# Expert coefficients fetched by indirect transfers instead of through TensorE, other PSUM banks, another order of the first batch, and sums of squares of two token tiles in one stationary block

## The chip, the cores and the metric

The kernel runs on one core of a Trainium2 chip. The metric is the device time of one execution in microseconds (us). A core has TensorE (matrix products; its weight loads are shown apart as PEld), VectorE (DVE), ScalarE (ACT), GpSimd (POOL) and SyncE (SP), which run side by side and wait for one another on semaphores. TensorE writes its results to eight PSUM banks of 128 x 512 float32.

## The reference

```python
xn = layernorm(x)                                    # x: 4 x 512 x 256
# recurrence
i, f, g = xn @ Wi.T, xn @ Wf.T, xn @ Wg.T
gate = sigmoid(f);  v = silu(i) * (1 - gate)
o = scan(gate, v)                                    # o[t] = gate[t] * o[t-1] + v[t]
o = o * rsqrt(mean(o * o) + EPS) * gnorm_w * g * sigmoid(g)
rec = o @ Wo.T
# experts: 128, the best 4 of each token; each is a mix of K = 8 basis functions of 128 channels
probs = softmax(xn @ w_router);  topk_p, topk_idx = top_k(probs, 4)
topk_w = topk_p / (sum(topk_p) + EPS)
basis = silu(xn @ w_gate) * (xn @ w_up)              # tokens x 8 x 128
mix = p / (sum(p) + EPS), p = amplitudes[..., 0]**2 + amplitudes[..., 1]**2     # 128 x 8
ffn = sum over e of topk_w[e] * expert_scale[idx[e]] * (sum over k of mix[idx[e], k] * basis[k]) @ w_down
shared = (silu(xn @ shared_w_gate) * (xn @ shared_w_up)) @ shared_w_down
out = x + rec + ffn + shared
```

For one token, the four chosen experts come down to 8 numbers (coef): the sum over the four of share times row of the 128 x 8 table mixw (mix times expert_scale).

## The kernel before

The four batches b of 512 tokens follow one another; a batch has NT = 4 token tiles j of 128 tokens, and channels in DC = 2 halves d. Every engine has its own program, an order written out by hand, with semaphores between them; nothing is reordered by a scheduler. All large products are three matmuls of a high and a low part (hi x hi, hi x lo, lo x hi), 128 x 512 for the channels and the units, 128 x 256 for the output.

TensorE does, in a batch b > 0: `recurrence` (forget, input, output gate for both d, 36 matmuls), `chosen_transpose`, `shared` gate and up (24 matmuls, with `coef_sums` between them), `unit(b, 0, 0)` and `unit(b, 0, 1)` (12 matmuls each: token tile j, half u of the 8 basis functions, into gate_ps[u] and up_ps[u]), `square_sums`, `unit(b, 1, 0)`, `mix_transpose(b, 0)`, `unit(b, 1, 1)`, `project_channels` and `project_mixed` of tile 0, and so on to tile 3. After `unit(b, 2, 0)` it transposes the normalised rows of the next batch (`transposes(b + 1)`), and before the last output tile it does the next batch's `router`.

The coefficients come as follows before the change. ScalarE copies the router's result to `logits`; VectorE finds the eight largest (`find`) and replaces the four largest by a mark (`mark`); ScalarE takes the exponentials (`exps`); `choose` keeps them where the mark stands (`chosen`, 128 tokens x 128 experts for each tile). TensorE transposes `chosen` (four 128 x 128 transposes), ScalarE copies the result (`take_chosenT`), TensorE multiplies it by mixw (`coef_sums`, four products with 9 columns), and VectorE divides (`coefs`). `mix(b, j, u)` on VectorE is the product act x up_ps (`basis_mul`, L598) and four multiply-adds with coef (L610, L613).

The sums of squares: ScalarE squares the state (`square`), the two halves d are added (`sumsq`, on VectorE in batch 0, on GpSimd later), and `square_sums` multiplies four blocks of 128 tokens by a column of ones. `mean_square` (L618) on VectorE takes the sums, and stands behind `mix(b, 0, 1)` there; TensorE waits for it before `mix_transpose(b, 0)`, since both use the bank aux. GpSimd goes on from it: rpow, rscale, then `normalise(b + 1)` (rstd and four xn tiles, L290). In batches after the first, GpSimd makes the low parts gated_lo and sha_l too (L294).

In batch 0 the inputs and weights are loaded while work goes on. rou_lo and down_lo are made by negating the rounded weights and adding the exact ones by an accumulating transfer from GpSimd's queue (`rou_rest`, L305; L319). At the start TensorE does transposes of the identity (`warm_up`, 18 + 6 + 5, and `BRIDGE` 6) until the first rows are there.

Of the kernel before, what the change touches and what calls it, by code (L numbers as in the profile page):

```python
# [19 lines left out]
P = 128  # L20


def layer_kernel(nc, x, router_w, rec_w, shared_w, routed_w, down_w, gnorm, amps, escale, out):
    fp32 = mybir.dt.float32
    fp32r = mybir.dt.float32r
    ALU = mybir.AluOpType
# [14 lines left out]
    LW = NE + NQ - TOPK  # L41
    PAD = -3.0e38
    MARK = 3.0e38
    LN_EPS, RMS_EPS, FFN_EPS = 1e-5, 1e-5, 1e-8
    WARM_UP = (18, 6, 5)
# [4 lines left out]
    with ctx:  # L50
# [30 lines left out]
        mixw = sb("mixw", [P, NK + 1])  # L81
        ones = sb("ones", [P, 1])
# [12 lines left out]
        logits = sb("logits", [P, NT, LW])  # L95
        marked = sb("marked", [P, NT, LW])
        top8 = sb("top8", [P, NT, NQ])
        keys = sb("keys", [P, NT, NQ])
# [3 lines left out]
        chosen = sb("chosen", [P, NT, NE])  # L102
        chosenT = sb("chosenT", [P, T])
# [8 lines left out]
        state2 = sb("state2", [P, DC, T])  # L112
        gs = sb("gs", [P, DC, T])
        sumsq = state2[:, 0]
        gated = decay
# [40 lines left out]
        consts_ready = sem("consts_ready")  # L156
# [3 lines left out]
        rechi_ready = sem("rechi_ready")  # L160
# [19 lines left out]
        keys_ready = sem("keys_ready")  # L180
        negmax_ready = sem("negmax_ready")
        marked_ready = sem("marked_ready")
        exp_ready = sem("exp_ready")
        chosen_ready = sem("chosen_ready")
        chosenps_ready = sem("chosenps_ready")
        chosenT_ready = sem("chosenT_ready")
        coefps_ready = sem("coefps_ready")
# [11 lines left out]
        state2_ready = sem("state2_ready")  # L199
        gs_ready = sem("gs_ready")  # L200
# [27 lines left out]
        MIX = NK * NT  # L228
        PJ = NT + 1

        forget_ps = [[wide[1], wide[0]]] + [[wide[1], wide[0]]] * LAST
        input_ps = [[gate_ps[0], gate_ps[1]]] + [[wide[1], wide[1]]] * LAST
        outgate_ps = [[up_ps[0], up_ps[1]]] + [[wide[0], wide[0]]] * LAST
        shgate_ps = [[wide[1], wide[0]]] + [[wide[1], wide[1]]] * LAST
        shup_ps = [[proj, wide[1]]] + [[wide[0], wide[0]]] * LAST
# [3 lines left out]
        def moments_at(b, h):  # L239
            return h + 1 if b == 0 else 2 + b  # L240

# [16 lines left out]
        def _(sp):  # L258
            sp.dma_start(x_sb[0][:, 0:HT], x_v[0][:, 0:HT]).then_inc(x_half_loaded, 16)
            sp.dma_start(rec_st[:, 0], rec_w[0]).then_inc(rec_loaded[0], 16)  # L260
            sp.dma_start(x_sb[0][:, HT:], x_v[0][:, HT:]).then_inc(x_loaded[0], 16)
            for w in range(1, 3):
                sp.dma_start(rec_st[:, w], rec_w[w]).then_inc(rec_loaded[w], 16)
            sp.dma_start(sha_st[:], shared_w).then_inc(sha_loaded, 16)
            sp.dma_start(x_sb[1][:], x_v[1]).then_inc(x_loaded[1], 16)
            for b in range(NB):
# [10 lines left out]
        def _(pool):  # L277
# [15 lines left out]
            def low_part(lo, whole, hi, done):  # L293
# [26 lines left out]
            for b in range(NB):  # L320
# [13 lines left out]
                if b < LAST:  # L334
                    normalise(b + 1)
# [678 lines left out]
```

## Time and profile before

| | |
|---|---|
| median of 3 runs | 211.11 us (210.96 to 211.45) |
| the profiled execution: its time | 211.86 us |
| the profiled execution: its span | 210.1 us |
| PE, PEld busy | 97%, 83% of the span |
| DVE, ACT, POOL busy | 70%, 43%, 25% |
| granted TensorE clock | 1.00 |

The span is what the profiler sees of the engines' work; the execution's time has 1.76 us around it. A busy TensorE row overlaps the next one, since matmuls are pipelined: the distance from one start to the next is the price, not the duration.

### The profile page before, as it was taken

The page shows a single profiled execution, that of the slowest core. Times are in us where ns is not written, and L with a number is a line of the kernel's source. Part 1 is how long each engine was busy: PE and PEld are TensorE (multiplying, and loading weights), DVE is VectorE, ACT ScalarE, POOL GpSimd, SP SyncE. Part 2 cuts the span into 40 slices and gives each one's busy share as a digit, 9 for nine tenths or more (in the row PEclk, how much of TensorE's full clock was granted, in tenths as well). Part 3 has the DMA queues.
Part 4 walks back from the last instruction along what each step waited for, and adds up shares of the span by engine and source line. Part 5 has one row for each costly group of instructions (what it writes and reads, how often), then busy time and mean ns, then how long its engine had stood idle before and what let it go on. Part 6 is the DMA issues. An engine that isn't in the chain of part 4 may idle for free.

```text
span 210.1 us, 3141 instructions
## 1 busy us (share of the span) xinstructions
PE 203.5 (97%) x1127; PEld 174.7 (83%) x1127; DVE 148.0 (70%) x394; ACT 90.2 (43%) x175; POOL 52.6 (25%) x57
## 2 busy tenths in 40 slices
PE   7899999989999999999999999999999999999994
PEld 7799878768898788888898788888889788888883
DVE  2686887988675948687677666687778573766764
ACT  2578891224239562215219754123326773221120
POOL 1712310590000074490000056192000029020000
PEclk9999999999999999999999999999999999999999
DMA  4999976000000020000001030000001000000001
GB/s 124 385 409 218 166 113 114 3 18 7 27 28 25 16 86 3 0 0 25 28 0 50 0 100 5 0 2 25 18 10 48 2 0 3 3 0 25 3 25 50
DMA packets 7041, 11.36 MB, mean 54 GB/s; under 512 B 1009, under 2 KB 5233, under 8 KB 7025
## 3 DMA queue, kind: packets, MB, share of 16 engines
q0 software_dynamic: 1440, 5.51, 11.3%
q1 hardware_dynamic: 5008, 5.51, 7.7%
q10 hardware_dynamic: 576, 0.14, 0.3%
q8 instruction: 9, 0.15, 0.3%
q14 instruction: 8, 0.06, 0.1%
HBM read 9.05 MB, written 2.10 MB: 53 GB/s over the span
## 4 chain that ended last, share of the span: by engine, by line
PE 81%; DVE 8%; DMA 7%; issue 1%; ACT 1%; SPq 0%; POOL 0%; DVEq 0%
PE wide L747 20%; PE gate_ps L825 20%; PE up_ps L825 19%; PE proj L754 9%; DMA rou_lo<-routed_w 4%; DMA x_sb<-x 3%; PE wide L770 3%; PE up_ps L754 2%; DVE mixed L613 2%; PE wide L762 1%; PE aux L840 1%; PE aux L848 1%; PE gate_ps L754 1%; DVE basis L598 1%; DVE bn L492 1%
## 5 line engine op out<-in xcount | busy, mean ns | idle before, releaser
L409 ACT ACTIVATE act<-gate_ps 128x512 f32<-128x512 f32 x32 | 19.1, 598 | 77.6 <-PE gate_ps L825 77.6
L613 DVE SCALAR_TENSOR_TENSOR mixed<-basis,coef,mixed 128x128 f32<-128x128 f32 x112 | 40.4, 361 | 4.0
L598 DVE TENSOR_TENSOR basis<-act,up_ps 128x512 f32<-128x512 f32 x32 | 22.0, 687 | 25.5 <-ACT act L409 25.5
L825 PE MATMUL gate_ps<-rou_hi,xT_hi 128*128 128x512 f32 x64 | 26.7, 417 | 0.2 <-DMA rou_lo<-routed_w 0.2
L825 PE MATMUL gate_ps<-rou_hi,xT_lo 128*128 128x512 f32 x64 | 25.3, 396 | 0.0
L825 PE MATMUL up_ps<-rou_hi,xT_hi 128*128 128x512 f32 x64 | 25.3, 395 | 0.0
L825 PE MATMUL up_ps<-rou_hi,xT_lo 128*128 128x512 f32 x64 | 25.3, 395 | 0.0
L825 PE MATMUL up_ps<-rou_lo,xT_hi 128*128 128x512 f32 x64 | 25.2, 394 | 0.0
L825 PE MATMUL gate_ps<-rou_lo,xT_hi 128*128 128x512 f32 x64 | 25.1, 393 | 0.0
L323 POOL TENSOR_TENSOR state<-state 128x512 f32<-128x512 f32 x3 | 3.8, 1272 | 85.1 <-ACT state L387 85.1
L747 PE MATMUL wide<-xT_hi,rec_hi 128*128 128x512 f32 (+1 forms) x40 | 15.6, 390 | 0.0
L290 POOL TENSOR_SCALAR xn<-x_sb,mv,rstd 128x256 f32<-128x256 f32 x12 | 15.3, 1282 | 0.6 <-POOL rstd L287 0.6
L747 PE MATMUL wide<-xT_hi,rec_lo 128*128 128x512 f32 (+1 forms) x40 | 15.4, 384 | 0.0
L747 PE MATMUL wide<-xT_lo,rec_hi 128*128 128x512 f32 (+1 forms) x40 | 15.3, 383 | 0.0
L825 PEld LDWEIGHTS gate_ps<-rou_hi,xT_hi 128*128 128x128 f32 x64 | 12.1, 189 | 3.1 <-issue 0.6
L825 PEld LDWEIGHTS gate_ps<-rou_hi,xT_lo 128*128 128x128 f32 x64 | 12.1, 189 | 2.8
L825 PEld LDWEIGHTS up_ps<-rou_hi,xT_lo 128*128 128x128 f32 x64 | 12.0, 188 | 2.9
L825 PEld LDWEIGHTS up_ps<-rou_hi,xT_hi 128*128 128x128 f32 x64 | 12.0, 188 | 2.8
L825 PEld LDWEIGHTS up_ps<-rou_lo,xT_hi 128*128 128x128 f32 x64 | 12.1, 188 | 2.7
L825 PEld LDWEIGHTS gate_ps<-rou_lo,xT_hi 128*128 128x128 f32 x64 | 12.1, 189 | 1.6
L747 PE MATMUL wide<-xT_hi,sha_hi 128*128 128x512 f32 x30 | 12.5, 415 | 0.0
L747 PE MATMUL wide<-xT_hi,sha_lo 128*128 128x512 f32 x30 | 11.8, 395 | 0.0
(189 smaller groups left out, 461.3 us busy)
## 6 DMA issues: line engine op xcount, KB each, us to landing
rou_hi<-routed_w POOLq DMA_DIRECT2D x4, 512.0 KB, 8.4
rou_lo<-routed_w POOLq DMA_DIRECT2D x4, 512.0 KB, 7.0
out<-out_sb SPq DMA_DIRECT2D x16, 128.0 KB, 1.7
x_sb<-x SPq DMA_DIRECT2D x3, 512.0 KB, 3.5
rec_st<-rec_w SPq DMA_DIRECT2D x3, 256.0 KB, 6.6
down_hi<-down_w POOLq DMA_DIRECT2D x1, 640.0 KB, 8.6
down_lo<-down_w POOLq DMA_DIRECT2D x1, 640.0 KB, 6.2
x_sb<-x SPq DMA_DIRECT2D x2, 256.0 KB, 4.6
```

The costliest lines, as they stand in the source:

```text
L290: nc.gpsimd.tensor_scalar(xn[:, j], x_sb[b % 2][:, j], mv[:, j, 0:1], rstd[:, j:j + 1], ALU.subtract, ALU.mult).then_inc(xn_ready, 1)
L323: nc.gpsimd.tensor_tensor(sumsq, state2[:, 0], state2[:, 1], ALU.add).then_inc(sumsq_ready, 1)
L409: nc.scalar.activation(act[u][:], gate_ps[u][:], ACT.Silu).then_inc(act_ready[u], 1)
L492: nc.vector.bn_stats(bn[:, j], x_sb[b % 2][:, j]).then_inc(bn_ready, 1)
L598: nc.vector.tensor_tensor(basis[u][:], act[u][:], up_ps[u][:], ALU.mult).then_inc(basis_ready[u], 1)
L613: nc.vector.scalar_tensor_tensor(m[:], basis[u][:, k * P:(k + 1) * P], c, m[:], ALU.mult, ALU.add).then_inc(mix_steps, 1)
L747: last = nc.tensor.matmul(ps, a, c, start=(n == 0), stop=(n == len(terms) - 1))
L754: last = nc.tensor.matmul(ps, a, c, start=(start and n == 0), stop=(stop and n == len(terms) - 1))
L762: last = nc.tensor.transpose(xt_ps[b][h][:, c:c + P], xn[:, HT * h + t, k * P:(k + 1) * P], ident[:])
L770: last = nc.tensor.matmul(router_ps[b][:, j * NE:(j + 1) * NE], xT[:, k, j * P:(j + 1) * P], router_sb[:, k], start=(k == 0), stop=(k == K ...
L825: last = nc.tensor.matmul(ps[:], part[:, k, s], r[:, w, k], start=(k == 0 and n == 0 and r is rou_hi), stop=(k == KC - 1 and n == 1 and r ...
L840: last = nc.tensor.matmul(aux[:, j * 16:j * 16 + NK + 1], chosenT[:, j * P:(j + 1) * P], mixw[:], start=True, stop=True)
```

## The change

In words:

- **Coefficients.** `mark`, `choose`, `chosen_transpose`, `take_chosenT` and `coef_sums` go. VectorE finds the places of the eight largest (`rank`, max_index) and the differences of the four best logits to the largest; ScalarE takes 4 exponentials a token more (`top_exps`); VectorE makes the four shares (`shares`). SP stores mixw once to a table in HBM. For each tile GpSimd issues four indirect transfers (`pick`), each of which fetches for each of the 128 tokens one row of 8 numbers of the table, and VectorE multiplies and adds (`coefs(b, j)`, two operations a tile).
- **Sums of squares.** ScalarE writes the squares so that tokens of the first half of the batch lie on partitions 0 to 63 and those of the second half on 64 to 127 (four operations of 64 x 256 for each d in place of one of 128 x 512). VectorE adds with three operations of 128 x 256 (also in the later batches, where GpSimd did it). `square_sums` then has two stationary blocks instead of four, each times two columns (`sides`).
- **Banks.** In the later batches the first input and output gate and the shared products with d = 0 go to gate_ps[1] and up_ps[1].
- **GpSimd to VectorE.** gated_lo and sha_l of the later batches move to VectorE. GpSimd now has the 16 picks of a batch in their place, ahead of its wait for the mean square.
- **First batch.** The second half of x is loaded ahead of the first recurrence weight; rec_high(0) moves to VectorE; the router comes after the forget gate; rou_lo 2 and 3 are negated ahead of `find`; down_lo is made ahead of the exponentials; warm-up 16 + 4 + 2; the statistics of batch 1 are split and placed around `mix(0, 0, 0)`; mixed_low(0, 0) comes ahead of shared_low.

```diff
-    WARM_UP = (18, 6, 5)
+    WARM_UP = (16, 4, 2)
...
-        input_ps = [[gate_ps[0], gate_ps[1]]] + [[wide[1], wide[1]]] * LAST
-        outgate_ps = [[up_ps[0], up_ps[1]]] + [[wide[0], wide[0]]] * LAST
+        input_ps = [[gate_ps[0], gate_ps[1]]] + [[gate_ps[1], wide[1]]] * LAST
+        outgate_ps = [[up_ps[0], up_ps[1]]] + [[up_ps[1], wide[0]]] * LAST
...
+            def pick(b, j):
+                pool.wait_ge(rank_ready, b * NT + j + 1)
+                for e in range(TOPK):
+                    nc.gpsimd.indirect_dma_start(picked[:, j, e], None, table,
+                                                 bass.IndirectOffsetOnAxis(rank8[:, j, e:e + 1], 0)).then_inc(picked_loaded[j], 16)
...
             def square(b, d):
                 sc.wait_ge(state_ready, b * DC + d + 1)
-                nc.scalar.activation(state2[:, d], state[:, d], ACT.Square).then_inc(state2_ready, 1)
+                for h in range(2):
+                    for r in range(2):
+                        nc.scalar.activation(state2[h * 64:h * 64 + 64, 2 * d + r], state[r * 64:r * 64 + 64, d, tokens(h)],
+                                             ACT.Square).then_inc(state2_ready, 1)
...
+            def rank(b):
                 for j in range(NT):
-                    nc.vector.match_replace(marked[:, j], keys[:, j], logits[:, j], MARK).then_inc(marked_ready, 1)
+                    nc.vector.max_index(rank8[:, j], top8[:, j], logits[:, j]).then_inc(rank_ready, 1)
+                nc.vector.tensor_tensor(shifted[:], top8[:, :, 0:TOPK], top8[:, :, 0:1].to_broadcast([P, NT, TOPK]),
+                                        ALU.subtract).then_inc(shifted_ready, 1)
...
+            def coefs(b, j):
+                dve.wait_ge(picked_loaded[j], 16 * TOPK * (b + 1))
+                dve.wait_ge(share_ready, b + 1)
+                nc.vector.tensor_tensor(weighed[:, j], picked[:, j],
+                                        share[:, j].rearrange("p (e o) -> p e o", o=1).to_broadcast([P, TOPK, NK]),
+                                        ALU.mult).then_inc(weighed_ready, 1)
+                dve.wait_ge(weighed_ready, coefs_at(b, j + 1))
+                nc.vector.reduce_sum(coef[:, j], weighed[:, j].rearrange("p e k -> p k e"), axis=AX.X).then_inc(coef_ready, 1)
...
             def square_sums(b):
-                pe.wait_ge(coef_ready, b + 1)
+                if b == 0:
+                    pe.wait_ge(sides_ready, 3)
+                pe.wait_ge(logits_ready, b + 1)
                 pe.wait_ge(sumsq_ready, b + 1)
-                for j in range(NT):
-                    last = nc.tensor.matmul(aux[:, j:j + 1], sumsq[:, j * P:(j + 1) * P], ones[:], start=True, stop=True)
+                for j in range(HT):
+                    last = nc.tensor.matmul(aux[:, 2 * j:2 * j + 2], sumsq[:, j * P:(j + 1) * P], sides[:], start=True,
+                                            stop=True)
...
                 else:
...
                     recur(b, 0)
-                    choose(b)
                     gate(b, 0)
                     recur(b, 1)
                     gate(b, 1)
                     shared_mul(b, 0)
-                    coefs(b)
+                    shares(b)
+                    gated_low(b, 0)
+                    gated_low(b, 1)
                     shared_mul(b, 1)
+                    sum_squares(b)
+                    coefs(b, 0)
```

**VectorE, batch 1, from the product of the shared expert to the mean square.** Before (names: sha_act is the shared product, bn, mv and vareps the statistics of batch 2):

```order
L581 TENSOR_TENSOR sha_act<-sha_act,wide 128x512
L586 SCALAR_TENSOR_TENSOR den<-expsum,aux 128x4
L589 RECIPROCAL deninv<-den 128x4
L591 TENSOR_TENSOR coef<-aux,deninv 128x32
L581 TENSOR_TENSOR sha_act<-sha_act,wide 128x512
L492 BN_STATS bn<-x_sb 128x6 x4
L497 BN_AGGR mv<-bn 128x2 x4
L499 TENSOR_SCALAR vareps<-mv 128x4
L598 TENSOR_TENSOR basis<-act,up_ps 128x512
```

Now, the same place:

```order
L598 TENSOR_TENSOR sha_act<-sha_act,up_ps 128x512
L602 TENSOR_REDUCE topsum<-topexp 128x4
L605 SCALAR_TENSOR_TENSOR den<-expsum,topsum 128x4
L607 RECIPROCAL deninv<-den 128x4
L609 TENSOR_TENSOR share<-topexp,deninv 128x16
L587 TENSOR_TENSOR gated_lo<-decay,gated_hi 128x512 x2
L598 TENSOR_TENSOR sha_act<-sha_act,wide 128x512
L581 TENSOR_TENSOR state<-state 128x256 x2
L583 TENSOR_TENSOR state<-state 128x256
L615 TENSOR_TENSOR weighed<-picked,share 128x32
L619 TENSOR_REDUCE coef<-weighed 128x8
L508 BN_STATS bn<-x_sb 128x6 x4
```

Two low parts, three additions and the coefficients of tile 0 have come in between the two shared products and the statistics; the statistics and basis follow as before.

**GpSimd, from the end of batch 0's loads to the middle of batch 1.** Before (state is the sum of squares):

```order
L305 DMA rou_lo<-routed_w 128x1024 x4
L319 DMA down_lo<-down_w 128x1280
L331 TENSOR_TENSOR rpow<-meansq,neghalf 128x4
L333 TENSOR_SCALAR rscale<-rpow 128x4
L287 TENSOR_TENSOR rstd<-vareps,neghalf 128x4
L290 TENSOR_SCALAR xn<-x_sb,mv,rstd 128x256 x4
L323 TENSOR_TENSOR state<-state 128x512
L294 TENSOR_TENSOR gated_lo<-decay,gated_hi 128x512 x2
L294 TENSOR_TENSOR sha_l<-sha_act,sha_h 128x512 x2
L331 TENSOR_TENSOR rpow<-meansq,neghalf 128x4
```

Now:

```order
L319 DMA rou_lo<-routed_w 128x1024 x4
L312 DMA picked<-mix_table,rank 128x8 x4
L335 DMA down_lo<-down_w 128x1280
L312 DMA picked<-mix_table,rank 128x8 x8
L340 TENSOR_TENSOR rpow<-meansq,neghalf 128x4
L342 TENSOR_SCALAR rscale<-rpow 128x4
L298 TENSOR_TENSOR rstd<-vareps,neghalf 128x4
L301 TENSOR_SCALAR xn<-x_sb,mv,rstd 128x256 x4
L312 DMA picked<-mix_table,rank 128x8 x20
L340 TENSOR_TENSOR rpow<-meansq,neghalf 128x4
```

The indirect transfers stand where the five large operations stood, four of them also ahead of down_lo, and eight ahead of the first rpow.

## Rows read from the trace of the kernel before

**Rows 1.** The page's first part: busy time, share of the span, instructions.

```profile
PE 203.5 (97%) x1127; PEld 174.7 (83%) x1127; DVE 148.0 (70%) x394; ACT 90.2 (43%) x175; POOL 52.6 (25%) x57
```

**Rows 2.** The longest waits of PE but the start: total us, times, longest.

```profile
PE proj L754 <- DVE mixedT_lo L622: 1.4, 1, 1.4
```

**Rows 3.** The chain that ended last: start us, us, the 36 recurrence matmuls of batch 1.

```profile
63.17 8.44 PE wide L747 x36
```

**Rows 4.** Timeline of PE in batch 1: start us, us, engine, line, operation.

```profile
71.21 0.40 PE L747 MATMUL wide<-xT_hi,rec_lo 128*128 128x512 f32 x1
...
72.12 0.39 PE L747 MATMUL wide<-xT_lo,sha_hi 128*128 128x512 f32 x1
...
74.44 0.39 PE L747 MATMUL wide<-xT_hi,sha_lo 128*128 128x512 f32 x1
...
75.81 0.40 PE L747 MATMUL wide<-xT_lo,sha_hi 128*128 128x512 f32 x1
...
83.75 0.39 PE L825 MATMUL up_ps<-rou_lo,xT_hi 128*128 128x512 f32 x1
83.97 0.95 PE L848 MATMUL aux<-ones,state 128*128 128x1 f32 x8
...
85.10 0.39 PE L825 MATMUL gate_ps<-rou_lo,xT_hi 128*128 128x512 f32 x1
```

**Rows 5.** Timeline of all engines in batch 1, in brackets the idle time before.

```profile
78.58 0.69 DVE L581 TENSOR_TENSOR sha_act<-sha_act,wide 128x512 f32<-128x512 f32 x1 [1.50 <-PE wide L747]
79.18 1.40 DVE L492 BATCH_NORM_STATS2 bn<-x_sb 128x6 f32<-128x256 f32 x4
...
81.61 0.69 DVE L598 TENSOR_TENSOR basis<-act,up_ps 128x512 f32<-128x512 f32 x1 [0.28 <-ACT act L409]
...
86.56 0.15 DVE L618 TENSOR_SCALAR meansq<-aux 128x4 f32<-128x4 f32 x1
86.80 1.03 POOL L331 TENSOR_TENSOR rpow<-meansq,neghalf 128x4 f32<-128x4 f32 x1 [5.50 <-DVE meansq L618]
...
87.66 0.27 PE L853 MATMUL aux<-ident,mixed 128*128 128x128 f32 x1
...
95.21 1.03 PE L762 MATMUL wide<-ident,xn 128*128 128x128 f32 x8
```

**Rows 6.** Groups by line: busy us, mean ns of one, idle before.

```profile
L290 POOL TENSOR_SCALAR xn<-x_sb,mv,rstd 128x256 f32<-128x256 f32 x12 | 15.3, 1282 | 0.6 <-POOL rstd L287 0.6
L370 ACT ACTIVATE expd<-logits,negmax 128x128 f32<-128x128 f32 x16 | 6.2, 392 | 0.5 <-DVE negmax L531 0.3
L387 ACT ACTIVATE state<-state 128x512 f32<-128x512 f32 x8 | 5.0, 632 | 6.7 <-DVE state L549 6.7
L564 DVE TENSOR_TENSOR gated_lo<-decay,gated_hi 128x512 fp32r<-128x512 f32 x2 | 1.3, 680 | 0.0
L591 DVE TENSOR_TENSOR coef<-aux,deninv 128x32 f32<-128x32 f32 x4 | 0.8, 191 | 0.1
```

**Rows 7.** One tile's instructions: duration ns min/median/max, first and last start.

```profile
L305 POOL DMA_DIRECT2D rou_lo<-routed_w x4: 846/884/1117, 15.1 to 22.4; - x4
```

**Rows 8.** Issues of transfers: size, us from issue to landing.

```profile
down_hi<-down_w POOLq DMA_DIRECT2D x1, 640.0 KB, 8.6
```

**Rows 9.** Timeline of batch 0.

```profile
10.26 0.60 POOL L311 DMA_DIRECT2D down_hi<-down_w  x1
...
20.03 1.28 ACT L379 ACT_TABLE_LOAD   x1
...
28.25 1.26 ACT L444 ACTIVATE down_lo<-down_hi 128x1280 fp32r<-128x1280 f32 x1
...
36.00 0.15 DVE L618 TENSOR_SCALAR meansq<-aux 128x4 f32<-128x4 f32 x1
...
37.10 0.27 PE L853 MATMUL aux<-ident,mixed 128*128 128x128 f32 x1
```

**Rows 10.** VectorE in one stretch of batch 0: stretch us, its length, busy (instructions).

```profile
22.03:36.00 13.97, 11.29 (x23) 1.00 0.77 133
```

More of the change, by code:

```diff
@@ L80, in layer_kernel @@
         escaled = sb("escaled", [P, 1])
-        mixw = sb("mixw", [P, NK + 1])
-        ones = sb("ones", [P, 1])
+        mixw = sb("mixw", [P, NK])
+        table = nc.dram_tensor("mix_table", [NE, NK], fp32, kind="Internal").ap()
+        sides = sb("sides", [P, 2])
         neghalf = sb("neghalf", [P, NT])
@@ L159, in layer_kernel @@
         waited_apart = sem("waited_apart")
-        rechi_ready = sem("rechi_ready")
+        rechi_ready = [sem(f"rechi_ready{w}") for w in range(3)]
         reclo_ready = sem("reclo_ready")
@@ L259, in _ @@
             sp.dma_start(x_sb[0][:, 0:HT], x_v[0][:, 0:HT]).then_inc(x_half_loaded, 16)
[L260 removed]
             sp.dma_start(x_sb[0][:, HT:], x_v[0][:, HT:]).then_inc(x_loaded[0], 16)
[L262 removed]
+            for w in range(3):
                 sp.dma_start(rec_st[:, w], rec_w[w]).then_inc(rec_loaded[w], 16)
@@ L335, in _ @@
                     normalise(b + 1)
+                    if b == 0:
+                        pick(0, 3)
+                    for j in range(NT):
+                        pick(b + 1, j)
         @block.scalar
@@ L437, in _ @@
                         shared_act(0, d)
-                    take_chosenT(0)
                     for d in range(DC):
                         square(0, d)
+                    unit_act(0, 0, 0)
                     for d in range(DC):
                         gated_high(0, d)
-                    sc.wait_ge(downhi_loaded, 16)
-                    nc.scalar.activation(down_lo[:], down_hi[:].bitcast(fp32), ACT.Copy, scale=-1.0).then_inc(downneg_ready, 1)
+                    unit_act(0, 0, 1)
+                    for d in range(DC):
+                        shared_high(0, d)
                 else:
@@ L691, in _ @@
                     sum_squares(0)
+                    tile_stats(1, slice(0, HT))
                 else:
+                    for d in range(DC):
+                        decays(b, d)
                     recur(b, 0)
-                    choose(b)
                     gate(b, 0)
@@ L708, in _ @@
                         gated_low(0, d)
-                    for d in range(DC):
-                        shared_low(0, d)
-                    stats(1)
+                    mixed_low(0, 0)
+                for d in range(DC):
+                    shared_low(b, d)
+                coefs(b, 1)
                 mix(b, 1, 0)
-                mixed_low(b, 0)
+                if b > 0:
+                    mixed_low(b, 0)
                 mix(b, 1, 1)
@@ L716, in _ @@
                 finish(b, 0)
+                coefs(b, 2)
                 mix(b, 2, 0)
@@ L724, in _ @@
                 finish(b, 1)
+                coefs(b, 3)
                 mix(b, 3, 0)
```

269 lines of the change are left out of this document (131 added, 138 removed).

## The prediction

> **What bounds the kernel now.** I read the page first, then the list of who waited for whom, then the chain that ended last, and then the timelines of one later batch and of the first. The page shows TensorE busy for 97% of the span [rows 1]: the reader is to see that no other engine can be the bound of the whole. The waits say that it hardly stands still after the start; the longest is 1.4 us in batch 0, where it waits for the low part of the first transposed mix [rows 2]. So what TensorE issues is the time, at the distance from one start to the next: 8.44 us for 36 matmuls of 512 columns, 0.234 us each [rows 3]. But this is true only as long as what it waits for is ahead of it. The timeline of batch 1 shows how far ahead: VectorE begins the first product of the mix at 81.61 after 0.28 us of idleness and has the mean square at 86.56, and TensorE comes for it at 87.66 [rows 5]. That is one microsecond of lead, and the change takes more than that from TensorE and adds work to VectorE in that stretch. The whole argument is about this place.
>
> **What TensorE no longer does.** From the start at 71.21 to the one at 72.12 there are two ordinary matmuls, 0.47 us, and the four transposes of chosen: 0.91 - 0.47 = 0.44 us [rows 4]. From 74.44 to 75.81: 1.37 - 0.47 = 0.90 us for coef_sums. From 83.75 to 85.10: 0.88 us for square_sums, which is eight records for four products (each float32 product has two). Half of its stationary blocks goes, and since one or nine columns cost the same here (0.88 against 0.90), two columns are no dearer than one: four of the records go, 0.1 us each, 0.40 us. Together 0.44 + 0.90 + 0.40 = 1.74 us a batch, 6.96 us for four. If everything else stayed hidden, this would be the gain.
>
> **What VectorE gets, batches 1 to 3.** I count from T, the start of the recurrence (63.17 in batch 1 [rows 3]). TensorE's first gates are ready at the same distance as before. The first shared up product ends 48 matmuls after T, at T + 11.25; its ScalarE partner is later: silu of the last gate is done at about T + 9.0, then come four squares of 64 x 256, then gated_hi, then sha_act. A 128 x 512 square takes 0.63 us [rows 6]. The small form is not in the trace: it can't be under a quarter of that, 0.16, nor over the whole, 0.63; two neighbours are 128 x 128 at 0.39 and 128 x 512 at 0.63, and with the overlap of neighbouring instructions I take 0.34, so 1.35 for four. With twice 0.55 to 0.6 for the next two, VectorE can begin the first shared product at T + 11.5. Then it has, without a pause:
> two shared products 1.2 (0.60 from 78.58 to 79.18 [rows 5]); four small dependent operations for the shares, 0.19 each by the coef row [rows 6], 0.8; two gated_low, 0.68 by its row, 0.6 from start to start, 1.2; three adds of 256 columns, none in the trace, between a small operation (0.19) and gated_low (0.68), I take 0.4, so 1.2; the two operations of coefs 0.5 with the wait between them; the statistics, 81.61 - 79.18 - 0.28 = 2.15. Sum 7.05: the mix begins at T + 18.55. Before, it began at 81.61 - 63.17 = T + 18.44. From there to the mean square were 4.95 us [rows 5]; since two units are 12 x 0.234 = 2.81 apart on TensorE and the second half of the mix takes the remaining 2.14, the first half held about 0.6 of waiting, which is gone when VectorE is behind: 4.4. So the mean square is done at T + 23.1. TensorE was at the mix transpose at 87.66 - 63.17 = T + 24.49, and would be now at 24.49 - 1.74 = T + 22.75. It waits 0.4 us. Behind this wait stand unit(b, 1, 1) and the output of tile 0. TensorE needs mixedT_lo after one unit and twelve matmuls of 256 columns, 2.8 + 1.4 after T + 23.15; VectorE has by then the two sha_l (1.2), coefs (0.5), the first half of the next mix (2.2) and mixedT_lo (0.3), T + 27.3 against T + 27.35. It fits by nothing to spare, and I let it pass. Batch 3 has no statistics of a next batch (2.15 us less), so there is no wait. Gain: 1.34 + 1.34 + 1.74 = 4.42 us. max_index in place of match_replace I cost at nothing: it stands at the end of the batch under TensorE's first gates; at the worst it doubles four operations of some 0.3 us there, and VectorE then waits for silu anyway. The new banks take nothing and add waits only on units long past. The small exponential (0.2) and the store of the table go beside other work, the first in a second in which ScalarE is not waited for, the second ahead of the first pick.
>
> **What GpSimd gets.** Sixteen indirect transfers of 128 rows from T + 1.2, when the first places are there, and behind them in its queue rpow, rscale and the next batch's xn, for which TensorE's transposes wait. No indirect transfer is in the trace. The nearest rows are the issues of the accumulating transfers, 0.85 to 1.12 us [rows 7]; I take 1.1, since an address for each row has to be read too. 16 x 1.1 = 17.6: done at T + 18.8, 4.3 us ahead of the mean square; the bounds from the rows, 0.85 and 1.12, give T + 14.8 and T + 19.1. From the mean square, rpow, rscale, rstd and four xn of 1.28 [rows 6] need about 7.8 us, to T + 30.9; TensorE's last transpose of xn, eight from 95.21 on, moves to about T + 31.3. So it just fits, and it decides from a price of (23.1 - 1.2 + 0.4) / 16 = 1.39 us.
>
> The SBUF — State Buffer page of the Trainium skill (SBUF: two separate sides) has a rule against this: a transfer issued from GpSimd has its descriptors written by GpSimd, and while VectorE runs a two-port operation on SBUF it can't write them, so that an issue of 620 ns became 3100 in its measurement. By 3.1 us each the sixteen would need 50 us, the length of a batch, and the kernel would be slower by tens of us. The trace here speaks mildly for it, since the longest issue of rows 7 is 1.12 against 0.85 for the shortest.
>
> **Batch 0.** TensorE would come to the first mix transpose at 37.10 - 1.74 [rows 9], less up to 0.6 (second half of x earlier, rou_lo 2 and 3 asked for 4 us earlier; my guess, which only the lower bound uses), at about 34.8. The seven warm-up transposes less cost nothing and gain nothing, since the first gates wait for rec_st, loaded later now; if x alone were waited for, they would be worth at most 1 us, and that too ends in the wait that follows. But ScalarE now makes down_lo ahead of the exponentials, and this waits for down_hi: issue at about 10.0 and 8.6 us to landing [rows 8, 9], so 18.6; down_lo 1.26, to 19.9; four exponentials of 0.39 [rows 6] and the small one, to 21.7. The table load for silu thus starts 1.7 us later than at 20.03 [rows 9], and the whole recurrence with it. From then to the mean square VectorE was busy 11.3 of 14.0 us [rows 10]. Now add two more adds (0.5), the statistics of batch 1 that came behind before (2.15), and keep 0.7 of the dependent waits: 14.65. 22.03 + 1.7 + 14.65 = 38.4. TensorE waits there until 38.4 and is 1.3 us later than before; it gets 1.4 back, since mixedT_lo is no longer late [rows 2]. The xn of batch 1 hang on the same mean square, rpow at 38.4 and some 9 us of GpSimd: 0.3 us late for the transposes. I take +0.3 us for batch 0. Bounds: if down_hi or the chain is earlier, TensorE's own gain, -1.74 - 1.4 - 0.6 = -3.7; if the picks' landing behind rou_lo in the same queue holds coefs(0, 0) up, +2.
>
> **The sum.** -4.42 + 0.3 = -4.1 us. On the profiled execution's own time that is 211.86 - 4.1 = 207.8; this execution is 0.75 above the median, so the median becomes 211.11 - 4.1 = 207.0. A measurement of this kernel can tell 0.2%, 0.4 us, from no change.
>
> **Rivals.**
> - *All hidden.* VectorE keeps its lead, since my small operations are priced too high or batch 0's chain starts earlier. For it: rows 5 show idleness of VectorE at 78.58 (1.50 us). Against it: the lead was one microsecond. Time: 211.1 - 6.96, and up to 1.4 us of batch 0, 203 to 205.4. Chance 0.22.
> - *VectorE is the bound.* The squares cost 0.45 each and the adds 0.5, VectorE starts 0.4 later and has 0.6 more, and the wait becomes 1.4 instead of 0.4 us in three batches (batch 3 has 1.1 of it left at most) and 1 us more in batch 0: 207.0 + 3 = 210.0. For it: none of the three forms is in the trace. Chance 0.16.
> - *The picks hold GpSimd up: slower.* One mechanism, of GpSimd's queue: an issue is dearer than 1.39 us, so that the sixteen end behind the mean square and xn is late for the transposes of batches 2 and 3. Each 0.1 us costs 32 x 0.1 = 3.2 us. At 1.51 us the gain is gone; at 1.6, 207.0 + 0.21 x 32 = 213.7. For it: sixteen issues in a row stand under a VectorE that is nearly without a pause, and the longest issue is a third over the shortest [rows 7]. Against it: none of them comes near 1.39. Chance 0.12. The rule of the Trainium skill's SBUF — State Buffer page cited above would make this one certain.
> - *Forecast*: 205.4 to 208.8, chance 0.50.
>
> Faster 0.86 (the forecast, all hidden and most of the second rival), same 0.03, slower 0.11. The range 203.8 to 210.0 leaves out the picks and the far end of all hidden.
>
> **What the profile will show.** Right: no L834 and L840 rows, four records of square sums a batch; waits of TensorE at the mix transpose for the mean square, some 0.4 us in batches 1 and 2, none in batch 3, 3 to 4 us in batch 0; period of a batch from 48.8 to 47.4; issues of picked near 1.1 us; mixedT_lo gone from the waits. Wrong: issues over 1.4 us and transposes that wait for xn; squares over 0.45 us; TensorE without a wait in batch 0, which would mean that down_hi lands earlier or that VectorE was not bound; a wait for picked on VectorE.

## The result, and the profile after

The kernel before took 211.11 us (median), the changed one 209.41 (207.99 to 210.07 in nine executions), ratio 0.9912 with a 95% interval of [0.9886, 0.9939]. That is 1.70 us less where 4.1 were forecast: the direction held and the time lies in the range, but less than half of the gain is there. The profiled execution after has its own 208.44 us and a span of 206.6, 3.5 less than the 210.1 before. So one pair of profiles seems to bear the sum out, and the medians don't. Both have to be explained. Here and below, a ratio is that of the mean times, over the kernel before as it was timed beside the run, with its 95% interval in brackets.

The page of the kernel after, its busy line, the granted clock in 40 slices, and the group of the picks:

```profile
PE 198.9 (96%) x1056; PEld 167.9 (81%) x1056; DVE 162.3 (79%) x449; ACT 96.2 (47%) x198; POOL 101.7 (49%) x106
...
PEclk9999998899999999999999999999999999999999
...
L312 POOL DMA_INDIRECT picked<-mix_table,rank x64 | 66.7, 1042 | 67.9 <-DVE rank L555 49.8
```

TensorE lost 4.6 us of work against [rows 1], VectorE gained 14, GpSimd nearly doubled. New is the 88 in the clock's line, from 31 to 41 us, in batch 0. Here is the kernel after, cut into batches, from one start of the recurrence to the next. The columns are the window, its length, the busy time of TensorE, its weight loads, VectorE, ScalarE and GpSimd, the granted clock, the DMA share and GB/s:

```profile
0.00:63.74 63.74, 59.28 (x337) 50.99 (x338) 49.17 (x142) 31.43 (x60) 35.11 (x42) 0.97 0.51 134
63.74:111.33 47.59, 47.37 (x250) 39.88 (x249) 38.87 (x109) 22.79 (x49) 23.33 (x23) 1.00 0.10 24
111.33:158.94 47.61, 47.38 (x249) 39.88 (x249) 38.98 (x109) 22.78 (x49) 24.69 (x23) 1.00 0.10 25
158.94:206.60 47.66, 44.90 (x224) 37.11 (x223) 35.29 (x95) 19.24 (x43) 18.58 (x18) 1.00 0.07 16
```

and the kernel before in a second profiled execution (run before2, below):

```profile
0.00:63.23 63.23, 58.82 (x360) 52.12 (x361) 47.52 (x132) 30.27 (x55) 17.66 (x26) 1.00 0.50 134
63.23:111.98 48.75, 48.75 (x265) 41.56 (x265) 34.70 (x94) 21.02 (x43) 13.66 (x12) 1.00 0.07 22
111.98:160.74 48.76, 48.76 (x266) 41.57 (x265) 34.75 (x94) 21.07 (x43) 13.69 (x12) 1.00 0.07 23
160.74:210.10 49.36, 46.58 (x241) 38.80 (x239) 30.94 (x80) 17.52 (x37) 7.59 (x7) 1.00 0.04 14
```

Batches 1, 2 and 3 fell from 48.78, 48.78 and 49.37 in the first execution to 47.59, 47.61 and 47.66: 1.19, 1.17 and 1.71, in sum 4.07, where 4.42 were forecast. The rest is batch 0, and its clock. There TensorE's timeline and the mean square read:

```profile
32.47 0.58 PE L883 MATMUL aux<-sides,state 128*128 128x2 f32 x4 [0.57 <-DVE state L583]
33.72 0.47 PE L871 MATMUL gate_ps<-rou_hi,xT_hi 128*128 128x512 f32 x1 [0.67 <-DVE basis L624]
...
35.04 0.63 PE L871 MATMUL gate_ps<-rou_hi,xT_lo 128*128 128x512 f32 x1
35.46 0.63 PE L871 MATMUL up_ps<-rou_hi,xT_lo 128*128 128x512 f32 x1
...
38.52 0.15 DVE L644 TENSOR_SCALAR meansq<-aux 128x4 f32<-128x4 f32 x1
...
38.75 0.31 PE L889 MATMUL aux<-ident,mixed 128*128 128x128 f32 x1 [0.45 <-DVE meansq L644]
```

From 35.04 to 35.46 are 0.42 us between starts instead of 0.234: for about eight matmuls the clock is at 1.2 instead of 2.4 GHz, after three short idle stretches (0.84 for rou_lo at 28.86, then these two). In this execution that costs nothing, because it falls ahead of the wait for the mean square and shortens it to 0.45 us. That is luck, as the runs below show: in the two other traces of this kernel it fell behind the wait.

### The profile page after: what moved, and what is told of

The parts are those of the page before. It is cut to its first block, busy times and chain, and to the rows that moved or that the text cites. A ratio compares the mean times of both kernels' runs of the same rounds, so it can differ in the third digit from the quotient of the medians.

```text
span 206.6 us, 3156 instructions
## 1 busy us (share of the span) xinstructions
PE 198.9 (96%) x1056; PEld 167.9 (81%) x1056; DVE 162.3 (79%) x449; ACT 96.2 (47%) x198; POOL 101.7 (49%) x106
## 4 chain that ended last, share of the span: by engine, by line
PE 60%; DVE 16%; DMA 8%; POOL 7%; issue 4%; ACT 3%; DVEq 0%; POOLq 0%
PE gate_ps L871 14%; PE up_ps L871 14%; PE wide L790 9%; PE proj L797 9%; DMA rou_hi<-routed_w 4%; DVE mixed L639 4%; PE up_ps L790 3%; PE gate_ps L790 3%; PE wide L813 3%; POOL xn L301 2%; DMA picked<-mix_table,rank 2%; DVE bn L508 2%; DVE basis L624 2%; PE up_ps L797 2%; ACT state L406 1%
## 5 line engine op out<-in xcount | busy, mean ns | idle before, releaser
L312 POOL DMA_INDIRECT picked<-mix_table,rank x64 | 66.7, 1042 | 67.9 <-DVE rank L555 49.8
L425 ACT ACTIVATE act<-gate_ps 128x512 f32<-128x512 f32 x32 | 19.1, 598 | 73.4 <-PE gate_ps L871 73.3
L871 PE MATMUL gate_ps<-rou_hi,xT_lo 128*128 128x512 f32 x64 | 25.9, 404 | 0.0
L871 PE MATMUL up_ps<-rou_hi,xT_lo 128*128 128x512 f32 x64 | 25.8, 404 | 0.0
L871 PE MATMUL gate_ps<-rou_lo,xT_hi 128*128 128x512 f32 x64 | 25.7, 401 | 0.0
L406 ACT ACTIVATE state<-state 64x256 f32<-64x256 f32 x32 | 13.2, 414 | 0.6
L429 ACT ACTIVATE mixedT_hi<-aux 128x128 fp32r<-128x128 f32 x16 | 4.4, 277 | 14.9 <-PE aux L889 14.9
L790 PE MATMUL wide<-xT_hi,rec_hi 128*128 128x512 f32 (+1 forms) x28 | 10.7, 382 | 0.0
L790 PE MATMUL wide<-xT_hi,rec_lo 128*128 128x512 f32 (+1 forms) x28 | 10.6, 378 | 0.0
L790 PE MATMUL wide<-xT_lo,rec_hi 128*128 128x512 f32 (+1 forms) x28 | 10.5, 376 | 0.0
```

The costliest lines, as they stand in the source:

```text
L312: nc.gpsimd.indirect_dma_start(picked[:, j, e], None, table, bass.IndirectOffsetOnAxis(rank8[:, j, e:e + 1], 0)).then_inc(picked_loaded[j] ...
L406: nc.scalar.activation(state2[h * 64:h * 64 + 64, 2 * d + r], state[r * 64:r * 64 + 64, d, tokens(h)], ACT.Square).then_inc(state2_ready, 1)
L425: nc.scalar.activation(act[u][:], gate_ps[u][:], ACT.Silu).then_inc(act_ready[u], 1)
L429: nc.scalar.activation(mixedT_hi[:], aux[:, 0:P], ACT.Copy).then_inc(mixedThi_ready, 1)
L790: last = nc.tensor.matmul(ps, a, c, start=(n == 0), stop=(n == len(terms) - 1))
L871: last = nc.tensor.matmul(ps[:], part[:, k, s], r[:, w, k], start=(k == 0 and n == 0 and r is rou_hi), stop=(k == KC - 1 and n == 1 and r ...
```

## The experiments

Theory A: the changed kernel lets TensorE stand in batch 0, the granted clock halves for a moment, and where it does so behind the mean square the time is lost; with it, batch 0 hangs on the landing of down_hi, since down_lo stands ahead of the exponentials. Theory B: something else in the first batch or the later ones varies. Each run is named by its label.

**again** is the changed kernel once more, to see which of its batches vary.

> The changed kernel unaltered, for a second look. Theory A (batch 0 differs from execution to execution, by the landing of the accumulating transfers and of the picks behind them in GpSimd's queue): batches 1 to 3 take 47.6, 47.6 and 47.7 us again within 0.1, and the start of batch 1's recurrence lies anywhere from 63.5 to 65.5 us. Theory B (the later batches vary, by the picks or by the clock): the start of batch 1 is at 63.7 again and one of the later batches differs by over 0.3 us. Median of the times near 209.4.

208.89 us (208.10 to 209.44), ratio 0.9893 [0.9871, 0.9916]. In the profiled execution the batches start at 64.51, 112.11 and 159.71: periods 47.60, 47.60 and 47.69. The later batches don't vary; batch 0 was 0.77 us longer than in the first profile, although the mix transpose came earlier (38.46, after 1.98 us of waiting). The halved clock came behind it this time, from 39.9 to 42.9 us.

**before2** is the kernel before.

> The kernel before, profiled a second time. Theory A (only batch 0 differs between executions): batches 1, 2 and 3 last 48.78, 48.78 and 49.37 again within 0.05, and the start of batch 1 lies by as much below 63.17 as this execution's time lies below 211.86; no stretch has a clock under 1.00. Theory B (all batches vary): the difference is spread over the batches.

Its rows are above: the later batches are within 0.03 of those of the first execution, and no stretch has a low clock. The second half of the expectation could not be tested, since this execution took 211.88 us, as the first profiled one (211.86), and began batch 1 at 63.23, as that one (63.17). The eleven timed beside it were 210.41 to 210.87 (median 210.56). So the two profiled executions of the kernel before stand 0.75 and 1.3 us above its medians; those of the kernel after don't (208.44, 209.20 and 209.71 by medians of 209.41, 208.89 and 209.41). Since the later batches repeat to 0.03, the surplus is probably in batch 0, but no trace shows an execution without it.

**coef_late** and **down_late** undo two moves of batch 0, the second on top of the first.

```diff
# coef_late
                     gate(0, 1)
-                    coefs(0, 0)
...
                     tile_stats(1, slice(0, HT))
+                    coefs(0, 0)
# down_late: besides, on ScalarE, down_lo's activation from ahead
# of the exponentials to behind outgate(0, 0) and outgate(0, 1)
```

> Only the coefficients of tile 0 in batch 0 moved behind the shared products, the sum of squares and the first statistics, so that a late pick holds none of these up. Theory A: the mean square of batch 0 comes 0.4 us earlier than in the profile of the changed kernel where the picks land at 29.4 us, and more where they land later; median 0.5 to 1 us below the changed kernel. Theory B: no difference over 0.3 us.

> As coef_late, and down_lo on ScalarE behind the two output gates instead of ahead of the exponentials. If the wait for down_hi on ScalarE sets batch 0's chain: silu's table load 0.8 us earlier, mean square 0.7 us earlier than in coef_late, median 0.4 to 0.7 us below it. If the load of VectorE or TensorE's wait for rou_lo sets it: within 0.3 us of coef_late.

coef_late: 208.43 us, ratio 0.9868 [0.9843, 0.9893], 0.46 below again, with intervals that overlap: coefs(0, 0) behind a late pick is worth little (the mean square at 38.01 instead of 38.23 in again). down_late: 207.62, ratio 0.9847 [0.9820, 0.9874], 1.27 below again. Silu's table load in coef_late and then in down_late:

```profile
18.93 1.28 ACT L447 ACTIVATE down_lo<-down_hi 128x1280 fp32r<-128x1280 f32 x1 [1.56 <-DMA down_hi<-down_w]
...
21.88 1.28 ACT L396 ACT_TABLE_LOAD   x1
```

```profile
20.40 1.28 ACT L396 ACT_TABLE_LOAD   x1
...
36.83 0.15 DVE L644 TENSOR_SCALAR meansq<-aux 128x4 f32<-128x4 f32 x1
```

The load starts 1.48 us earlier and the mean square 1.18, both more than the 0.8 and 0.7 expected. The median is 0.81 below coef_late, where 0.4 to 0.7 was expected. So the wait for down_hi on ScalarE does set the start of batch 0's chain. The times of down_late fall in two groups: 206.81, 206.87 and 207.15 with a mean granted clock of 0.998 to 1.000, and 208.09, 208.19 and 208.65 with 0.989 to 0.992. That makes the clock a second cost beside the chain's start; the runs with transposes below test it.

**four_blocks** takes the sums of squares back: one square of 128 x 512 for each d, one addition, four stationary blocks with one column.

```diff
-                for h in range(2):
-                    for r in range(2):
-                        nc.scalar.activation(state2[h * 64:h * 64 + 64, 2 * d + r], ..., ACT.Square)
+                nc.scalar.activation(state2[:, d], state[:, d], ACT.Square).then_inc(state2_ready, 1)
...
-                for j in range(HT):
-                    last = nc.tensor.matmul(aux[:, 2 * j:2 * j + 2], sumsq[:, j * P:(j + 1) * P], sides[:], ...)
+                for j in range(NT):
+                    last = nc.tensor.matmul(aux[:, j:j + 1], sumsq[:, j * P:(j + 1) * P], ones[:], ...)
```

> The changed kernel with the sums of squares as before: one square of 128 x 512 for each half of the channels, one addition on VectorE, four stationary blocks on TensorE. If VectorE's arrival at the mean square sets the pace in batches 0 to 2, as forecast: TensorE has 0.4 us more and VectorE about 0.8 us less in each, so batch 0 0.5 to 1 us shorter, batches 1 and 2 longer by 0.15 us (their wait of 0.25 goes), batch 3 longer by 0.4; median within 0.5 us of the changed kernel. If TensorE's own work sets the pace: 4 x 0.4 = 1.6 us longer.

208.56 us, ratio 0.9882 [0.9858, 0.9906], not told apart from the two columns of again (0.9893). Its batches:

```profile
63.52:111.02 47.50, 47.50 (x253) 40.27 (x253) 38.35 (x107) 20.73 (x43) 23.45 (x23) 1.00 0.10 24
111.02:158.51 47.49, 47.49 (x253) 40.25 (x253) 38.21 (x107) 20.72 (x43) 24.71 (x23) 1.00 0.10 24
158.51:206.60 48.09, 45.31 (x229) 37.47 (x227) 35.01 (x93) 17.23 (x37) 18.60 (x18) 1.00 0.07 16
```

Here TensorE is busy through all of batches 1 and 2. The two-column blocks take 0.4 us from it, and gain that only in batch 3 (48.09 to 47.66). In batches 1 and 2 they lose 0.1, since VectorE comes too late for them; the expectation had them gain 0.15 there. From silu's table load to the mean square batch 0 is 15.96 us (22.39 to 38.35), against 16.63 and 16.15 in the two first traces of the changed kernel, so 0.2 to 0.7 us shorter. The waits of TensorE for the mean square in the changed kernel, from 60 us on, are a total of 0.5 us in two:

```profile
PE aux L889 <- DVE meansq L644: 0.5, 2, 0.2
```

**moments_late** gives VectorE that time back.

```diff
                 if 0 < b < LAST:
-                    stats(b + 1)
+                    dve.wait_ge(x_loaded[b + 1], 16)
+                    tile_stats(b + 1, slice(0, NT))
...
                 mean_square(b)
+                if 0 < b < LAST:
+                    moments(b + 1, slice(0, NT))
```

> The changed kernel with the second part of VectorE's statistics (four aggregations and the sum with the small constant, some 0.75 us) behind the mean square of batches 1 and 2 instead of ahead of the mix. Theory A (in batches 1 and 2 VectorE sets when TensorE may transpose the first mix; the 0.22 us of wait and some 0.1 us of restart are what the two-column blocks lose there): the mean square comes 0.7 us earlier after the start of the batch, TensorE waits for it no longer, the period falls from 47.60 to 47.2 or 47.25 in both, 0.7 us in all. Theory B (the wait only moves to the next thing VectorE makes, sha_l or mixedT_lo): the wait has another name and the period stays at 47.6.

```profile
64.63:111.74 47.11, 47.11 (x249) 39.88 (x249) 38.61 (x109) 22.76 (x49) 23.17 (x23) 1.00 0.09 25
111.74:158.87 47.13, 47.13 (x249) 39.90 (x249) 38.78 (x109) 22.77 (x49) 24.23 (x23) 1.00 0.10 25
```

No wait for the mean square is left in these batches, and the period is 0.48 us shorter in both: theory A, by a little more than it said. The mean square came 0.52 us earlier in the batch (T + 22.34 instead of T + 22.86), where 0.7 was expected. What the wait cost can be read at the mix transpose of batch 1, in the changed kernel and then in moments_late:

```profile
86.21 0.40 PE L871 MATMUL up_ps<-rou_lo,xT_hi 128*128 128x512 f32 x1
86.83 0.31 PE L889 MATMUL aux<-ident,mixed 128*128 128x128 f32 x1 [0.22 <-DVE meansq L644]
...
87.26 0.40 PE L871 MATMUL gate_ps<-rou_lo,xT_hi 128*128 128x512 f32 x1
```

```profile
87.10 0.40 PE L874 MATMUL up_ps<-rou_lo,xT_hi 128*128 128x512 f32 x1
87.33 0.27 PE L892 MATMUL aux<-ident,mixed 128*128 128x128 f32 x1
...
87.68 0.40 PE L874 MATMUL gate_ps<-rou_lo,xT_hi 128*128 128x512 f32 x1
```

The distance is 1.05 us in the one and 0.58 in the other. So a wait that the list shows as 0.22 costs 0.47. The list counts it from the end of the row before (86.21 + 0.40), but without a wait the transpose starts before that end, 0.23 us after the start (87.10 to 87.33). The remaining 0.08 are lost between the transpose and the second matmul behind it. The median, 208.70 (ratio 0.9899 [0.9881, 0.9917]), doesn't tell it from again, because batch 0 was at its worse, the start of batch 1 at 64.63 and the clock at 0.99 in five of six.

**fill**, **pair_after**, **pair_fill** and **down_late_fill** keep TensorE busy in batch 0 with transposes of ident, whose result nobody reads. pair_fill is fill again, beside the changed kernel on one chip; down_late_fill has down_late's edits too.

```diff
                 if b == 0:
+                    fill(4)          # not in down_late_fill
                 square_sums(b)
                 unit(b, 1, 0)
+                if b == 0:
+                    fill(15)
                 pe.wait_ge(meansq_ready, b + 1)
```

> The changed kernel with 4 transposes more on TensorE ahead of the sums of squares and 15 more ahead of the first mix transpose, both in batch 0 only, into a bank nobody reads then. Theory A (what the change lost in batch 0 is the halved granted clock that follows TensorE's idle stretches: 8 matmuls at 0.43 instead of 0.234 us, 1.2 to 1.5 us): the granted clock is 1.00 throughout in every run, the mean square of batch 0 comes at the same time as before within 0.3, and the median falls by 0.8 to 1.3 us below the changed kernel's 208.9 to 209.4, to some 208.0. Theory B (the executions differ by the landing of transfers): the median stays within 0.3 us of the changed kernel's and the spread of 2 us between runs stays.

> The changed kernel once more, on one chip with pair_fill. So far it had 208.0 to 210.1 us in 15 timed executions, most with a granted clock of 0.99. Both theories: median 209.0 to 209.5, some 1.6 to 2.0 below the kernel before.

> The kernel fill once more, beside the changed kernel on the same chip. Theory A in full (the halved clock costs its 1.05 us in every execution that shows 0.99): median 0.7 to 1.0 below pair_after. Theory A and B mixed (the clock is one part; the other, from execution to execution, is when the chain behind down_hi starts): 0.2 to 0.7 below, the spread between executions staying near 1 us although the clock is 1.00. Theory B alone: within 0.2.

fill alone had 208.42 us, ratio 0.9904 [0.9886, 0.9921]: the clock 1.00 in all six as theory A said, but against again's 0.9893 no gain. The two stood on different chips, where the kernel before had 210.56 and 210.97, a difference as large as half of what was looked for; hence the pair. pair_after had 209.41 (ratio 0.9925 [0.9898, 0.9952]), pair_fill 208.56 (0.9893 [0.9874, 0.9912]), 0.85 us less, though the intervals overlap. The size is that of theory A in full. But the filled kernel still scatters by 0.9 us (208.22 to 209.08; fill by 1.1) at a clock of 0.997 to 1.00, as the mixed theory said: something besides the clock varies.

The executions of the kernels without filling can also be sorted by their mean clock (mean time, number of executions):

| kernel | clock 0.989 to 0.992 | clock 0.997 to 1.000 |
|---|---|---|
| changed kernel, all three runs | 209.34 (18) | 208.40 (4) |
| coef_late | 208.94 (3) | 207.74 (3) |
| down_late | 208.31 (3) | 206.94 (3) |
| four_blocks | 208.96 (3) | 208.06 (3) |

The lower clock goes with 0.9 to 1.4 us more in each; in moments_late, with one execution at the higher clock against five, it is 0.5. Two traces show where that time is lost. pair_after, and then pair_fill, at the first mix transpose:

```profile
38.98 0.31 PE L889 MATMUL aux<-ident,mixed 128*128 128x128 f32 x1 [1.99 <-DVE meansq L644]
...
40.11 0.62 PE L871 MATMUL gate_ps<-rou_hi,xT_lo 128*128 128x512 f32 x1
40.53 0.63 PE L871 MATMUL up_ps<-rou_hi,xT_lo 128*128 128x512 f32 x1
...
43.52 0.29 PE L797 MATMUL proj<-down_hi,gated_hi 128*128 128x256 f32 x1
```

```profile
36.87 1.80 PE L922 MATMUL wide<-ident 128*128 128x128 f32 x15
39.01 0.31 PE L889 MATMUL aux<-ident,mixed 128*128 128x128 f32 x1 [0.34 <-DVE meansq L644]
...
42.00 0.28 PE L797 MATMUL proj<-down_hi,gated_hi 128*128 128x256 f32 x1
```

The transpose comes at the same time, 38.98 and 39.01. Then the unit of twelve matmuls takes until 43.52 in the one and 42.00 in the other, 1.5 us. By the start of batch 1 (65.02 and 64.00) 1.02 of them are left; about half of the difference is a wait of 0.3 us for xn that only the filled kernel has. The TensorE: Matmul & The Clock Gate page of the Trainium skill (HAM oscillation — how this bites in real kernels) warns of this: what follows an idle stretch of TensorE can run at the lower clock. The trace agrees, with 1.99 us of waiting and 0.42 to 0.43 us from matmul to matmul behind it.

> down_late (down_lo made behind the output gates on ScalarE, coefs of tile 0 behind the squares on VectorE) with 15 transposes more on TensorE ahead of the first mix transpose. Theory A: clock 1.00 in every run; the three of six runs of down_late that had a clock of 0.99 were 208.1 to 208.7, the three with 1.0 were 206.8 to 207.2, so all runs now lie at 206.8 to 207.2: median 207.0. Theory B: median within 0.3 of down_late's 207.6.

207.15 us, ratio 0.9836 [0.9823, 0.9848]. All five executions are within 207.11 to 207.25, clock 1.00: theory A's median was 207.0, theory B's 207.6. With the wait for down_hi off the chain, the coefficients of tile 0 later and the clock held, the scatter of the changed kernel (2.1 us) is gone. The three faster executions of down_late had 206.8 to 207.15, so the filling itself may cost up to 0.3, or the other chip does.

**five_picks** asks where the rival of GpSimd's queue would decide. It issues a fifth transfer for each tile, whose row nobody uses.

```diff
-                for e in range(TOPK):
+                for e in range(TOPK + 1):
...
-                dve.wait_ge(picked_loaded[j], 16 * TOPK * (b + 1))
+                dve.wait_ge(picked_loaded[j], 16 * (TOPK + 1) * (b + 1))
...
```

> The changed kernel with a fifth indirect transfer for each tile (20 a batch instead of 16), whose row isn't used. The rival of the prediction (GpSimd's queue decides from (23.1 - 1.2 + 0.4)/16 = 1.39 us an issue): at the measured distance of 1.25 us sixteen end at T + 21.6, 1.4 us ahead of the mean square; twenty end at T + 27, 3.9 us later, so that rpow, rstd and xn of the next batch are late for the transposes by some 3.4 us in batches 1 and 2, and by some 2.5 in batch 0 (15 instead of 12 ahead of rpow): 8 to 9.5 us slower than the changed kernel, 217 to 219 us, and TensorE's waits name xn. The other theory (the picks are hidden however many there are, the issues only look serial): within 1 us of the changed kernel.

221.73 us, ratio 1.0521 [1.0506, 1.0537], some 12.5 above the changed kernel, and 9.9 to 11.2 by the spans of the profiled executions. The direction and the wait are those expected (TensorE's waits name xn, 7.2 us in ten), but the loss is larger than the 8 to 9.5 us expected. In batch 1:

```profile
91.19 0.94 POOL L312 DMA_INDIRECT picked<-mix_table,rank  x1 [0.30 <-issue]
92.15 1.05 POOL L340 TENSOR_TENSOR rpow<-meansq,neghalf 128x4 f32<-128x4 f32 x1
...
94.93 4.98 POOL L301 TENSOR_SCALAR xn<-x_sb,mv,rstd 128x256 f32<-128x256 f32 x4 [0.21 <-POOL rstd L298]
...
99.97 0.44 PE L805 MATMUL wide<-ident,xn 128*128 128x128 f32 x2 [0.91 <-POOL xn L301]
```

Batch 1 went from 65.01 to 115.97, 50.96, which is 3.36 over the 47.60 of the changed kernel, as expected. Batch 2 took 53.98 us, 6.4 more. Its four waits for xn sum to 3.1 us against 2.6 in batch 1, but between them the clock fell: granted 0.50 from 150 to 156 us, with 0.42 us or more from one matmul to the next until 156.3. The expectation had left that out. The same lateness cost once as waiting and once more as clock.

**combined** is down_late_fill with moments_late.

> down_late_fill and moments_late together. Both of theory A: down_late_fill had 207.1 to 207.25 in all runs, less 0.7: 206.4, spread under 0.3 us, clock 1.00 in every run. Theory B: 207.1.

206.40 us, ratio 0.9804 [0.9772, 0.9835]; five executions from 206.03 to 206.49 and one at 208.27, clock 1.00 in all. What happened in the one is open, and the expected spread of 0.3 isn't met. The median is the best of all kernels here, 4.4 us under the kernel before.

## Why the prediction was wrong

**Later batches, -4.42: the mechanism held, the size was 0.35 short.** TensorE's own gain of 1.74 us is there but for 0.07: once nothing waits (moments_late), the period is 48.78 - 47.11 = 1.67 less. The mix transpose came at 86.83 - 63.74 = T + 23.09, forecast T + 23.15, and the wait for the mean square stands in the list. It cost 0.48 us where 0.4 was forecast. Those two differences make up the 0.15 us missing in each of batches 1 and 2. The single prices hold less well than their sum. By the profile after, in its groups and then in batch 1:

```profile
L406 ACT ACTIVATE state<-state 64x256 f32<-64x256 f32 x32 | 13.2, 414 | 0.6
L581 DVE TENSOR_TENSOR state<-state 128x256 f32<-128x256 f32 x8 | 3.0, 416 | 0.0
...
72.66 1.73 ACT L406 ACTIVATE state<-state 64x256 f32<-64x256 f32 x4
74.42 0.63 ACT L411 ACTIVATE gated_hi<-decay 128x512 fp32r<-128x512 f32 x1
...
75.64 0.69 DVE L598 TENSOR_TENSOR sha_act<-sha_act,up_ps 128x512 f32<-128x512 f32 x1 [0.70 <-ACT sha_act L415]
...
82.36 0.69 DVE L624 TENSOR_TENSOR basis<-act,up_ps 128x512 f32<-128x512 f32 x1
```

Four squares of 64 x 256 hold ScalarE for 1.76 us (72.66 to 74.42), 0.44 each, where 0.34 each and 1.35 in all were forecast. So VectorE began the first shared product at T + 11.90 and not T + 11.5. From there to the mix it took 6.72 us and not 7.05, since the small operations, the coefficients and the statistics were each a little cheaper, and the mix began at T + 18.62, forecast T + 18.55. Two errors of 0.3 to 0.4 us cancelled, which was luck.

**GpSimd's queue: right in that it holds nothing up, short in its price.** The last two rows of batch 1's sixteen:

```profile
84.36 0.99 POOL L312 DMA_INDIRECT picked<-mix_table,rank  x1 [0.30 <-issue]
86.84 1.42 POOL L340 TENSOR_TENSOR rpow<-meansq,neghalf 128x4 f32<-128x4 f32 x1 [1.49 <-DVE meansq L644]
```

An issue takes 0.95 us (median; mean 1.04), but 0.30 us pass before the next, so most begin 1.25 apart and the sixteen on average 1.29, where 1.1 was forecast and 1.12 was the upper bound. They end at T + 21.6, beyond the forecast range of T + 14.8 to T + 19.1, and the lead on the mean square was 1.4 us and not 4.3. The prediction had no term for the time between two issues. By its own sum 1.39 was to decide, and five_picks shows that the lead was indeed used up by four more issues. The SBUF — State Buffer page of the Trainium skill (SBUF: two separate sides) gives 3100 ns for a transfer from GpSimd beside a VectorE tensor_copy, and the prediction took that as the price of an issue. The trace shows nothing like it, with VectorE busy for 79% of the span: the longest of the 64 issues is 1939 ns.

**Batch 0, +0.3: this step failed.** Its chain was forecast well: the table load at 21.89 for 21.7, the mean square at 38.52 for 38.4, mixedT_lo gone from the waits. Part of that was luck: down_hi was issued at 9.19 and not at 10.0, and took 9.7 us to land and not 8.6. Against the profile of before the start of batch 1 moved by 0.57. TensorE's waits were forecast as 3 to 4 us at the mix transpose. They came as four: in again 0.30, 0.60, 0.67 and 1.98, in sum 3.55, so the amount was right and the place only for the last. But the step priced an idle TensorE as waiting alone, and took nothing for the clock behind it. The halved clock costs 1.02 us where it falls behind the mean square (pair_after and pair_fill). A mean clock of 0.989 to 0.992 stands in 18 of the 22 executions of the changed kernel; the 45 of the kernel before that were timed beside these runs have none under 0.997. In the first profile after, it fell ahead of the wait and cost nothing, which is why that pair of profiles looks like the forecast.

**From the profile to the median: this failed too.** I carried a sum made on one execution to the median of others. The later batches gained 4.07 in the traces. By the medians the whole gained 1.70, so if they gained as much there, batch 0 lost 2.37. An estimate of its parts is 0.57 from the pair of profiles (forecast 0.3), 1.02 for the clock, and 0.75 that the profiled execution of before stands above its median, in sum 2.34. That the 0.75 belongs to batch 0 is likely but not shown, and what causes it stays open. down_late_fill, which undoes two moves of batch 0 and holds the clock, gets some 1.6 us of the loss back by the ratios (0.9912 - 0.9836 = 0.76%).

**The rivals.** All hidden was wrong: two of the later batches wait. Of the rivals' times, the 210.0 us of "VectorE is the bound" lies nearest to the 209.41 measured, but not by its mechanism: its wait of 1.4 us in the later batches was 0.2 by the list and 0.48 in the period. Its sum is also wrong in itself: 1 + 1 + 1.1 us in the later batches and 1 in batch 0 give 211.1, not 210.0.

## What to carry to other kernels

An idle stretch opened on TensorE costs its length, and it can cost the clock as well. Here that was about eight matmuls at 0.43 instead of 0.234 us, in most executions and not in all. Give that term a price and a chance, and look where it falls: ahead of another wait it was free, behind the last one it cost 1.02 us. Filling the stretch with work that nobody reads kept the clock at 0.997 to 1.00 in all 22 executions of the four runs that had it. Work taken from the bounding engine is gained only as far as the next engine has lead; with one microsecond of lead, moving some 0.5 us of VectorE's work behind the meeting point was worth 0.48 us a batch, and the cut of 0.40 us that used the lead up was worth nothing in batches 1 and 2. Make the sum on one profile, but look at a second one of before, and at the scatter, ahead of carrying it to a median.

## What the runs showed of the hardware

- In the first trace after, an indirect transfer of 128 rows of 32 B cost GpSimd 0.95 us (median of 64), and the next began 1.25 us after it began, 0.30 of it between the two. Nine of the 64 took 1.11 to 1.94. The data landed 2.3 us after the issue (median; the longest 7.3).
- The granted clock fell after waits of TensorE of 0.84, 0.57 and 0.67 us in one trace, of 0.19, 0.72 and 0.67 in another (five_picks), and after one of 1.98 or 1.99 us on top of such waits in four others (again, coef_late, pair_after, moments_late); the halved stretch held seven or eight matmuls of 512 columns in each, and nine in batch 2 of five_picks. In the traces of down_late and four_blocks it didn't fall after 1.98 and 1.99 us, and in the two of the kernel before not after 1.39 and 1.40. What decides it in one execution and not in the next stays open.
- A square of 64 partitions by 256 columns took 0.41 us on ScalarE, one of 128 by 512 0.63 [rows 6]: a quarter of the elements for two thirds of the time. Four of the small ones held the engine for 1.76 us.
